# Layer 1's shared expert as a stream of its own units, and the table of expert tiles made inside its loop

## The chip, the core and the metric

The kernel runs on one core of a Trainium2 chip. The metric is device time in microseconds of one execution. Engines are TensorE (PE), VectorE (DVE), ScalarE (ACT), GpSimd (POOL) and SyncE (SP), each with its own instruction stream; semaphores order them.

## What is computed

8192 tokens of 128 numbers go through two layers, each a graph network and a mixture of experts with eight experts and the two best for each token. In layer 0 the graph network uses the eigenvectors of a normalised Laplacian. The change lies in the second half of layer 1, behind the graph network and its two batch norms:

```python
shared = gelu(x @ W1s + b1s) @ W2s + b2s            # 128 -> 512 -> 128, every token
rw = softmax(x @ Wr); topw, topi = top_k(rw, 2); topw = topw / sum(topw)
h = gelu(x @ W1p[e] + b1p[e])                        # the two chosen experts e
priv = h @ W2p[e] + b2p[e]
x_out = x_in + shared + sum over the two experts of topw * priv
```

where `x` is the layer norm of `x_in`.

## The kernel before, in words

The tokens are cut into 16 tiles of 512. The stage of the change is `gnn1_pe`, `gnn1_act`, `gnn1_dve` and `gnn1_pool` (lines 1547 to 1700): one loop of 23 steps (`A1_STEPS`) written out on each engine in program order. In step s these things happen for tile s or for tiles some steps back.

- Tile s: TensorE transposes the output of the graph network (t1, L1570), DVE adds it to X (L1667) and makes the sums of the layer norm (L990 to L995), ScalarE takes the root (L1632), DVE writes the normalised rows into the payload (L1676, L1678), and ScalarE copies them for the second send (L1636). DVE makes the input of the next tile's t1 ahead of that (`affine`, L1656).
- Tile s - 2: TensorE transposes the normalised rows (t2, L1580), ScalarE copies them to `x1` (L1626).
- Tile s - 3: the router's logits (L789).
- Routing of a group of two tiles: `choose` on DVE in odd steps (L801 to L825), an exp on ScalarE (L841), then in the next even step `count` on TensorE (L850, L851) and `place` on DVE (L860 to L877). GpSimd then sends the eight blocks of the group to their experts' rows in memory (L891). The last group is placed in step 20.
- Tile s - 6 (`LAG`): the shared expert. Four ups (128x512, L1554), four gelus (L1616), four downs into one bank (L1561), a drain on ScalarE (L1645), a transpose back one step later (L1601), an add into X on DVE (L1686). All eight matmuls of a tile, and the transpose of the tile before, stand in one step.

After the loop, TensorE's `totals` (L971) sums the counts (L975), DVE's `table` (L899) makes the table of expert tiles from them: the limits (L947), each tile's first row and expert, the slots of the second choices (`second_slots`, L969), an empty goal (L953). `totals` spreads the limits over the partitions (L978), and `table` ends with `real` (L956).

Then the experts run over 71 tiles (`NT`) of 256 rows. Tile j's rows are loaded by SP (L1205), turned on TensorE (L1347) and copied (L1266), its weights copied by DVE (L1255, L1256); four ups (L1362), four gelus (L1331), four downs (L1371); DVE adds the bias and multiplies with the gate (L1278, L1283). GpSimd has one queue for two things (`experts_pool`, L1211): 64 sends of the second choices (L891), and two scatters of each finished tile's rows (give-back, L1224). Give-back j stands behind every eight sends, then the give-backs of the other tiles follow. Tile 25 (`PURE`) is the first that SP loads only when all second sends have landed.

Biases for the experts (`b2p`) are loaded by SP over the shared expert's weights, so they wait for its last drain.

Of the kernel before, what the change touches and what calls it, by code (L numbers as in the profile page):

```python
# [763 lines left out]
class Router:  # L764
# [134 lines left out]
    def table(self, dve, own):  # L899
# [51 lines left out]
        if self.split:  # L951
            self.second_slots(own, count[:, E8:2 * E8], one_base, tb["f"][:, 0:E8], tb["look"])
        own.chain(V.memset(self.t["goal"], NOWHERE))  # L953
        dve.wait_ge(s("limit_row"), self.past("limit_row", 1))
        for h in range(2):
# [14 lines left out]

    def totals(self, pe):  # L971

        T, s = self.nc.tensor, self.s
        pe.wait_ge(s("carried"), self.past("carried", GROUPS))
        T.matmul(self.total, self.t["ones"], self.t["carry"][:, GROUPS, :], start=True,  # L975
                 stop=True).then_inc(s("total"), 1)
        pe.wait_ge(s("limits"), self.past("limits", 1))
        T.matmul(self.limit, self.t["ones"], self.t["tb"]["diag"][:, 0:NT], start=True,  # L978
                 stop=True).then_inc(s("limit_row"), 1)

# [354 lines left out]
def experts_pe(nc, pe, S, t, ps, layer):  # L1335
# [28 lines left out]
    def down(j, c):  # L1364
# [9 lines left out]
        ins.then_inc(s("down"), 1)  # L1374

    turn_in(0)
    for j in range(NT):
# [164 lines left out]

A1_STEPS = TILES + 7
LAG = 6


def gnn1_pe(nc, pe, S, t, ps, route):
    T = nc.tensor

    def up(i, c):  # L1550
        n = CH1 * i + c
        if n >= 2:
            pe.wait_ge(S("a1_hh"), n - 1)
        T.matmul(ps[2 + c % 2][:, :], t["WS"][:, c * P:(c + 1) * P], t["x1"][i % 5], start=True,  # L1554
                 stop=True).then_inc(S("a1_up"), 1)

    def down(i, c):
        pe.wait_ge(S("a1_hh"), CH1 * i + c + 1)
        if c == 0 and i >= 1:
            pe.wait_ge(S("a1_yt"), i)  # L1560
        T.matmul(ps[4][:, :], t["WS"][:, (CH1 + c) * P:(CH1 + c + 1) * P], t["sh"][c % 2], start=(c == 0),  # L1561
                 stop=(c == CH1 - 1)).then_inc(S("a1_down"), 1)

    for s in range(A1_STEPS):
        if s < TILES:
            pe.wait_ge(S("a1_gm"), s + 1)
            if s >= 1:
                pe.wait_ge(S("a1_xadd"), s)
            for q in range(PAIRS):
                ins = T.transpose(ps[0][:, q * P:(q + 1) * P], t["mgm"][s % 2][:, q * P:(q + 1) * P], t["ident"])  # L1570
            ins.then_inc(S("a1_t1"), 1)
        if s >= 6 and s % 2 == 0 and (s - 6) // 2 < GROUPS:
            route.count(pe, (s - 6) // 2)
        if 2 <= s < TILES + 2:
            i = s - 2
            pe.wait_ge(S("a1_xh"), i + 1)
            if i >= 1:
                pe.wait_ge(S("a1_xT"), i)
            for q in range(PAIRS):
                ins = T.transpose(ps[1][:, q * P:(q + 1) * P], t["pay"][0][:, i * PAIRS + q, 0:P], t["ident"])  # L1580
            ins.then_inc(S("a1_t2"), 1)
        i = s - LAG
        if 0 <= i < TILES:
            if i == 0:
                pe.wait_ge(S("w1_in"), 32)
            up(i, 0)
            up(i, 1)
        if 3 <= s < TILES + 3:
            pe.wait_ge(S("a1_xT"), s - 2)
            route.logits(pe, s - 3, t["x1"][(s - 3) % 5])  # L1590
        if 0 <= i < TILES:
            down(i, 0)
            up(i, 2)
            down(i, 1)
            up(i, 3)
        if 1 <= i <= TILES:
            pe.wait_ge(S("a1_yt"), i)
            if i >= 2:
                pe.wait_ge(S("a1_xsh"), i - 1)
            for q in range(PAIRS):  # L1600
                ins = T.transpose(ps[6][:, q * P:(q + 1) * P], t["syt"][:, q * P:(q + 1) * P], t["ident"])  # L1601
            ins.then_inc(S("a1_tb"), 1)
        if 0 <= i < TILES:
            down(i, 2)
            down(i, 3)


def gnn1_act(nc, act, S, t, ps, route):
    A = nc.scalar

    def gelu(i, c):
        n = CH1 * i + c
        act.wait_ge(S("a1_up"), n + 1)
        if n >= 2:
            act.wait_ge(S("a1_down"), n - 1)
        A.activation(t["sh"][c % 2], ps[2 + c % 2][:, :], ACT.Gelu,  # L1616
                     bias=t["WS"][:, 2 * CH1 * P + c:2 * CH1 * P + c + 1]).then_inc(S("a1_hh"), 1)

    for s in range(A1_STEPS):
        i = s - LAG  # L1620
        if 2 <= s < TILES + 2:
            j = s - 2
            act.wait_ge(S("a1_t2"), j + 1)
            if j >= 5:
                act.wait_ge(S("a1_up"), CH1 * (j - 4))
            A.copy(t["x1"][j % 5], ps[1][:, :]).then_inc(S("a1_xT"), 1)  # L1626
        if 0 <= i < TILES:
            gelu(i, 0)
            gelu(i, 1)
        if s < TILES:  # L1630
            act.wait_ge(S("a1_var"), s + 1)
            A.activation(t["sd"][:, 1, :], t["sd"][:, 0, :], ACT.Sqrt).then_inc(S("a1_root"), 1)  # L1632
        if 1 <= s <= TILES:
            act.wait_ge(S("a1_xh"), s)
            qs = slice((s - 1) * PAIRS, s * PAIRS)
            A.copy(t["pay"][1][:, qs, 0:P], t["pay"][0][:, qs, 0:P]).then_inc(S("a1_dup"), 1)  # L1636
        if s >= 5 and s % 2 == 1 and (s - 5) // 2 < GROUPS:
            route.exp(act, (s - 5) // 2)
        if 0 <= i < TILES:
            gelu(i, 2)  # L1640
            gelu(i, 3)
            act.wait_ge(S("a1_down"), CH1 * (i + 1))
            if i >= 1:
                act.wait_ge(S("a1_tb"), i)
            A.activation(t["syt"], ps[4][:, :], ACT.Identity,  # L1645
                         bias=t["WS"][:, 2 * CH1 * P + CH1:2 * CH1 * P + CH1 + 1]).then_inc(S("a1_yt"), 1)


def gnn1_dve(nc, dve, own, S, t, ps, route):
    V, X = nc.vector, t["X"]  # L1650

    def affine(T):

        if T >= 2:
            dve.wait_ge(S("a1_t1"), T - 1)
        V.tensor_scalar(t["mgm"][T % 2], t["OUT1"][:, T * TOK:(T + 1) * TOK], t["bn2"][:, 0, 0:1], t["bn2"][:, 1, 0:1],  # L1656
                        ALU.mult, ALU.add).then_inc(S("a1_gm"), 1)

    dve.wait_ge(S("bn2_ready"), 1)
    affine(0)  # L1660
    for s in range(A1_STEPS):
# [12 lines left out]
        if s < TILES:  # L1674
# [6 lines left out]
            dve.wait_ge(S("a1_xh"), s + 1)  # L1681
        i = s - LAG - 1
        if 0 <= i < TILES:
            xt = X[:, i * PAIRS:(i + 1) * PAIRS, :]
            dve.wait_ge(S("a1_tb"), i + 1)
            V.tensor_tensor(xt, xt, pairs(ps[6][:, :]), ALU.add).then_inc(S("a1_xsh"), 1)  # L1686

# [30 lines left out]
def build(nc, d, out, scratch):  # L1718

    with ExitStack() as ctx:  # L1720
# [45 lines left out]
        t["tb"]["v"] = r[:, 24 * E8 + P:24 * E8 + P + 1]  # L1766
        t["tb"]["cmp"] = U1[:, P:P + 3 * E8 * 32]
        free = P + 3 * E8 * 32
        t["second"], t["after"] = U1[:, free:free + N], U1[:, free + N:free + 2 * N]
        assert free + 2 * N <= WB[1]  # L1770
        t["tb"]["look"] = U1[:, WB[1] + P:WB[1] + P + TOK]
        t["bn"], t["mv"], t["sd"] = sb("bn", [P, PAIRS, 6]), sb("mv", [P, PAIRS, 2]), sb("sd", [P, 3, PAIRS])
# [11 lines left out]
        def take(n):  # L1784
            return room(work, n)
# [6 lines left out]
        t["yt"] = [room(PAY, TS).rearrange("p (h c) -> p h c", h=2) for _ in range(2)]  # L1792
        t["b2p"] = W[:, E8 * WB[1]:E8 * WB[1] + E8 * P]
        at[0] = 0
# [4 lines left out]
        t["mgm"] = [take(TOK) for _ in range(2)]  # L1799
        t["x1"] = [take(TOK) for _ in range(5)]  # L1800
        t["sh"] = [take(TOK) for _ in range(2)]
        t["syt"] = take(TOK)

# [29 lines left out]
        def _(sp):  # L1833
# [15 lines left out]
            sp.wait_ge(S("a1_t1"), TILES)  # L1849
            sp.wait_ge(S("a1_yt"), TILES)  # L1850
            sp.dma_start(t["b2p"], d["b2p"]).then_inc(S("b2p_in"), 16)
# [3 lines left out]
        @block.tensor  # L1855
        def _(pe):
            eig_tensor(nc, pe, S, E, C, m, ps)
            pe.wait_ge(S("kroute_in"), 16)
            gnn0_pe(nc, pe, S, E, t, ps, routes[0])
            routes[0].totals(pe)  # L1860
            experts_pe(nc, pe, S, views[0], ps, 0)
            mix_pe(nc, pe, S, t, ps)
            out_pe(nc, pe, S, t, ps)
            gnn1_pe(nc, pe, S, t, ps, routes[1])
            routes[1].totals(pe)
            experts_pe(nc, pe, S, views[1], ps, 1)

        @block.vector
        def _(dve):
# [8 lines left out]
            gnn0_dve(nc, dve, own, S, t, ps, routes[0])  # L1878
            routes[0].table(dve, own)
            experts_dve(nc, dve, own, S, views[0], ps, routes[0])  # L1880
            mix_dve(nc, dve, own, S, t)
# [3 lines left out]
            gnn1_dve(nc, dve, own, S, t, ps, routes[1])  # L1885
            routes[1].table(dve, own)
            experts_dve(nc, dve, own, S, views[1], ps, routes[1])
# [72 lines left out]
```

## Time and profile before

| | us |
|---|---|
| median of 3 runs | 1459.84 |
| lowest, highest | 1459.71, 1461.5 |
| the profiled execution | 1460.73 |
| its span, from the first to the last instruction | 1459.0 |
| TensorE's mean granted clock in it | 0.939 |

Busy in the span: PE 1096.0 us (75%), DVE 934.8 (64%), ACT 650.5 (45%), POOL 605.3 (41%). These shares are means over stages with different limits; the stage of the change begins at about 943.7 us and the experts of layer 1 at about 1139.7. In a row of a timeline the engine's idle time ahead of the instruction stands in brackets, with what ended it. A granted clock of 1.00 is 2.4 GHz, 0.50 is 1.2 GHz.

### The profile page before, as it was taken

To read this page: it belongs to the slowest core of one execution; us is meant where nothing else is said; L and a number is where in the kernel's file an instruction comes from. 1 tells how busy PE (TensorE), PEld (TensorE's weight loads), DVE (VectorE), ACT (ScalarE), POOL (GpSimd) and SP (SyncE) were. 2 spreads that over 40 slices of the span, in tenths; PEclk is the share of its full clock that TensorE was granted. 3 is DMA by queue.
4 is the path that set the end of the run, shared out by engine and by line. 5 is a ranking of instruction groups with operands and counts; after the bars stand their busy time and mean duration, and the time that the engine had idled before them with its cause. 6 is when DMAs were issued, how large, how long until landed. Compare 5 with 4: busy or idle time off the path is not lost. (4 is left out here: it accounts for less than half of the span.)

```text
span 1459.0 us, 23166 instructions
## 1 busy us (share of the span) xinstructions
PE 1096.0 (75%) x6172; PEld 886.0 (61%) x6172; DVE 934.8 (64%) x3416; ACT 650.5 (45%) x1813; POOL 605.3 (41%) x591
## 2 busy tenths in 40 slices
PE   3455577415876399899999566869999799799990
PEld 3444475313654288788888433355454698799990
DVE  5555578875888566566677565787752655456673
ACT  3777865501444022222222277547774244344440
POOL 3000000000245777777744600003444577777764
PEclk9999999999999599999999799869999899899995
DMA  9993000000001223222234410000000232222436
GB/s 229 425 429 153 1 1 0 1 0 1 14 32 37 63 77 81 74 81 78 78 112 125 168 78 1 0 6 25 30 30 31 82 84 78 83 87 83 142 108 230
DMA packets 59265, 125.45 MB, mean 86 GB/s; under 512 B 13132, under 2 KB 39636, under 8 KB 57600
## 3 DMA queue, kind: packets, MB, share of 16 engines
q0 software_dynamic: 20000, 73.21, 13.3%
q1 hardware_dynamic: 39136, 50.78, 13.1%
q8 instruction: 50, 0.82, 0.3%
q14 instruction: 79, 0.65, 0.2%
HBM read 50.77 MB, written 74.99 MB: 86 GB/s over the span
## 5 line engine op out<-in xcount | busy, mean ns | idle before, releaser
L891 POOL DMA_INDIRECT rows<-pay,slot x256 | 261.5, 1022 | 482.6 <-issue 431.7
L1224 POOL DMA_INDIRECT planes<-work,goal x284 | 299.9, 1056 | 131.2 <-issue 57.4
L1371 PE MATMUL bank<-pay 128*128 128x128 f32 (+1 forms) x1988 | 276.1, 280 | 0.0
L1371 PEld LDWEIGHTS bank<-pay 128*128 128x128 f32 (+1 forms) x1988 | 263.5, 193 | 10.4 <-DVE pay L1304 0.2
L1331 ACT ACTIVATE pay<-bank,pay 128x256 f32<-128x256 f32 x284 | 125.8, 474 | 167.9 <-PE bank L1362 167.9
L1327 ACT ACTIVATE pay<-bank 128x256 f32<-128x256 f32 (+1 forms) x213 | 81.4, 382 | 246.8 <-PE bank L1360 213.2
L1362 PE MATMUL bank<-pay 128*128 128x256 f32 x568 | 136.9, 385 | 2.1 <-DVE pay L1266 2.1
L1359 PE MATMUL bank<-pay 128*128 128x256 f32 (+1 forms) x426 | 128.9, 385 | 0.6 <-DVE pay L1266 0.6
L1360 PE MATMUL bank<-pay 128*128 128x256 f32 (+1 forms) x426 | 128.2, 383 | 0.0
L181 PE MATMUL bank<-consts,u 63*64 63x1 f32 (+61 forms) x372 | 60.4, 274 | 89.7 <-DVE u L167 88.9
L1304 DVE TENSOR_TENSOR pay<-pay,bank 128x256 f32<-128x256 f32 (+1 forms) x213 | 88.8, 417 | 59.5 <-PE bank L1371 30.8
L1256 DVE COPY pay<-wreg 128x1066 f32 (+1 forms) x142 | 103.5, 729 | 26.8 <-issue 26.8
L1362 PEld LDWEIGHTS bank<-pay 128*128 128x128 f32 x568 | 104.2, 194 | 14.0 <-DVE pay L1256 2.4
L181 PEld LDWEIGHTS bank<-consts,u 63*64 63x64 f32 (+61 forms) x372 | 51.2, 215 | 95.1 <-DVE u L167 94.1
L1360 PEld LDWEIGHTS bank<-pay 128*128 128x128 f32 (+1 forms) x426 | 76.8, 180 | 16.8
L1359 PEld LDWEIGHTS bank<-pay 128*128 128x128 f32 (+1 forms) x426 | 71.6, 181 | 11.3 <-issue 1.1
L1347 PE MATMUL bank<-consts,pay 128*128 128x128 f32 x284 | 55.7, 279 | 27.8 <-DMA pay<-rows 27.8
L1561 PE MATMUL bank<-work,wreg 128*128 128x512 f32 x128 | 65.3, 612 | 5.7 <-ACT work L1616 5.6
L1266 DVE COPY pay<-bank 128x256 f32<-128x256 f32 x142 | 59.5, 419 | 15.3 <-PE bank L1347 15.0
L1278 DVE TENSOR_TENSOR pay<-bank,pay 128x256 f32<-128x256 f32 x71 | 30.1, 424 | 57.9 <-PE bank L1371 57.8
L1554 PE MATMUL bank<-work,wreg 128*128 128x512 f32 x128 | 63.5, 598 | 0.0
L366 PE MATMUL bank<-u,consts 128*128 128x28 f32 (+1 forms) x192 | 54.5, 395 | 7.8 <-DVE u L301 5.6
(399 smaller groups left out, 1983.2 us busy)
## 6 DMA issues: line engine op xcount, KB each, us to landing
rows<-pay POOLq DMA_DIRECT2D x10, 3432.0 KB, 55.7
pay<-rows SPq DMA_DIRECT2D x142, 130.0 KB, 2.2
u<-planes SPq DMA_DIRECT2D x64, 256.0 KB, 3.5
planes<-work,goal POOLq DMA_INDIRECT x284
wreg<-in_w SPq DMA_DIRECT2D x1, 4264.0 KB, 24.7
wreg<-in_w SPq DMA_DIRECT2D x1, 4112.0 KB, 13.2
X<-in_x SPq DMA_DIRECT2D x2, 2048.0 KB, 20.0
rows<-pay,slot POOLq DMA_INDIRECT x256, 2.4
```

What stands on the lines that cost most here:

```text
L181: T.matmul(out, A[0:rows, col:col + 1].to_broadcast([rows, N]), rhs, start=True, stop=True).then_inc(hp, 1)
L891: return self.nc.gpsimd.indirect_dma_start(out=xs, out_offset=bass.IndirectOffsetOnAxis(ap=self.t["slot"][:, k, q:q + 1], axis=0), in_=sel ...
L1224: nc.gpsimd.indirect_dma_start(out=planes, out_offset=bass.IndirectOffsetOnAxis(ap=t["goal"][:, j * 2 + h:j * 2 + h + 1], axis=0), in_=t[" ...
L1256: V.tensor_copy(t["wst"][j % 2][:, 0:WB[layer]], W[:, bass.ds(expert * WB[layer], WB[layer])]).then_inc(s("w"), 1)
L1304: V.tensor_tensor(t["hh"][c][0:w, :], t["hs"][c][0:w, :], ps[c][0:w, TS:2 * TS], ALU.mult).then_inc(s("hh"), 1)
L1327: A.activation(t["hs"][c][0:w, :], ps[c][0:w, 0:TS], ACT.Silu).then_inc(s("hs"), 1)
L1331: A.activation(t["hh"][c], ps[c][:, 0:TS], ACT.Gelu, bias=t["wst"][j % 2][:, 2 * CH1 * P + c:2 * CH1 * P + c + 1]).then_inc(s("hh"), 1)
L1359: T.matmul(ps[c][0:n, 0:TS], w[:, a:a + n], x, start=True, stop=True)
L1360: T.matmul(ps[c][0:n, TS:2 * TS], w[:, HID0 + a:HID0 + a + n], x, start=True, stop=True).then_inc(s("up"), 1)
L1362: T.matmul(ps[c][:, 0:TS], w[:, c * P:(c + 1) * P], x, start=True, stop=True).then_inc(s("up"), 1)
L1371: ins = T.matmul(ps[4 + j % 2][:, h * P:(h + 1) * P], t["hh"][c][0:n, h * P:(h + 1) * P], t["wst"][j % 2][0:n, at + c * P:at + (c + 1) * P ...
L1561: T.matmul(ps[4][:, :], t["WS"][:, (CH1 + c) * P:(CH1 + c + 1) * P], t["sh"][c % 2], start=(c == 0), stop=(c == CH1 - 1)).then_inc(S("a1_d ...
```

## The change

The eight matmuls of the shared expert of a tile become eight units with a fixed order: up 0, up 1, down 0, up 2, down 1, up 3, down 2, down 3 (k = 0 to 7). The 128 units of all tiles form one stream, of which each step from step 3 on takes the next six (`RATE`), two ahead of the logits and four behind them. The loop has 25 steps. The transpose back of the tile before stands ahead of k = 2, the drain ahead of k = 0. DVE adds a transposed tile at the end of the step after that of its transpose.

`totals` and `table` are each cut in two. In step 20 TensorE sums the counts and DVE makes the table; in step 22 TensorE spreads the limits; in step 23 DVE makes `real`. In DVE's step 20 the table stands ahead of the adds of shared tiles. Layer 0 calls the parts one after the other, as before.

`x1` gets a buffer for each tile (in the room of the graph network's output), the gelu's output four and the drain's output two. The table's working space moves to another region, and `b2p` to one that is free when the first scatter has landed, for which SP now waits. Ahead of the first expert tile TensorE waits for the last shared add.

```diff
-A1_STEPS = TILES + 7
-LAG = 6
+RATE = 6
+UNITS = 2 * CH1 * TILES
+A1_STEPS = 3 + -(-UNITS // RATE)
+LAST_PLACED = 2 * GROUPS + 4
+
+
+def units(s):
+
+    return range(max(0, RATE * (s - 3)), min(UNITS, max(0, RATE * (s - 2))))
+
+
+def unit(n):
+
+    i, k = divmod(n, 2 * CH1)
+    return i, k, k in (0, 1, 3, 5), (0, 1, 0, 2, 1, 3, 2, 3)[k]
...
 def gnn1_pe(nc, pe, S, t, ps, route):
...
+    def back(i):
+        pe.wait_ge(S("a1_yt"), i + 1)
+        if i >= 1:
+            pe.wait_ge(S("a1_xsh"), i)
+        for q in range(PAIRS):
+            ins = T.transpose(ps[6][:, q * P:(q + 1) * P], t["syt"][i % 2][:, q * P:(q + 1) * P], t["ident"])
+        ins.then_inc(S("a1_tb"), 1)
+
+    def shared(n):
+        i, k, rising, c = unit(n)
...
+        if k == 2 and i >= 1:
+            back(i - 1)
+        if rising:
+            up(i, c)
+        else:
+            down(i, c)
...
+        if s == LAST_PLACED:
+            route.sum_counts(pe)
+        if s == LAST_PLACED + 2:
+            route.spread_limits(pe)
...
+        todo = units(s)
+        for n in todo[:2]:
+            shared(n)
         if 3 <= s < TILES + 3:
             pe.wait_ge(S("a1_xT"), s - 2)
-            route.logits(pe, s - 3, t["x1"][(s - 3) % 5])
+            route.logits(pe, s - 3, t["x1"][s - 3])
+        for n in todo[2:]:
+            shared(n)
+    back(TILES - 1)
...
 def gnn1_act(nc, act, S, t, ps, route):
...
+    def shared(n):
+        i, k, rising, c = unit(n)
+        if k == 0 and i >= 1:
+            out(i - 1)
+        if rising:
+            gelu(i, c)
...
 def gnn1_dve(nc, dve, own, S, t, ps, route):
...
-        i = s - LAG - 1
-        if 0 <= i < TILES:
-            xt = X[:, i * PAIRS:(i + 1) * PAIRS, :]
-            dve.wait_ge(S("a1_tb"), i + 1)
-            V.tensor_tensor(xt, xt, pairs(ps[6][:, :]), ALU.add).then_inc(S("a1_xsh"), 1)
+        if s == LAST_PLACED:
+            route.table(dve, own)
+        if s == LAST_PLACED + 3:
+            route.real_rows(dve, own)
+        for n in units(s - 1):
+            i, k, rising, c = unit(n)
+            if k == 2 and i >= 1:
+                add_shared(i - 1)
...
 def experts_pe(nc, pe, S, t, ps, layer):
...
+    if layer == 1:
+        pe.wait_ge(S("a1_xsh"), TILES)
     turn_in(0)
...
         @block.sync
...
             sp.wait_ge(S("a1_t1"), TILES)
-            sp.wait_ge(S("a1_yt"), TILES)
+            routes[1].all_sent(sp)
             sp.dma_start(t["b2p"], d["b2p"]).then_inc(S("b2p_in"), 16)
```

## Rows read from the trace of the kernel before

**Rows 1.** The page, its head: the span of the profiled execution

```profile
span 1459.0 us, 23166 instructions
```

**Rows 2.** Chain of waits in order of time: start us, us, what

```profile
1243.57 2.37 DMA rows<-pay,slot
```

**Rows 3.** Timeline of POOL: start us, us, line, operation, tiles, count, [idle before <-releaser]

```profile
1140.02 0.98 POOL L891 DMA_INDIRECT rows<-pay,slot  x1 [13.93 <-DVE slot L969]
...
1150.82 1.28 POOL L1224 DMA_INDIRECT planes<-work,goal  x1 [0.33 <-issue]
```

**Rows 4.** Timeline of PE: end of the shared expert, first tiles, tile 25

```profile
1129.64 0.66 PE L1601 MATMUL bank<-consts,work 128*128 128x128 f32 x4 [0.78 <-ACT work L1645]
...
1136.54 0.70 PE L978 MATMUL bank<-tb,consts 128*128 128x71 f32 x2 [6.11 <-DVE tb L947]
...
1142.42 3.75 PE L1362 MATMUL bank<-pay 128*128 128x256 f32 x8 [2.07 <-DVE pay L1266]
...
1148.87 1.89 PE L1362 MATMUL bank<-pay 128*128 128x256 f32 x8
...
1249.21 0.69 PE L1347 MATMUL bank<-consts,pay 128*128 128x128 f32 x2 [12.18 <-DMA pay<-rows]
```

**Rows 5.** Timeline of DVE: the table's first and last, expert tiles 0 and 1

```profile
1130.94 0.16 DVE L919 TENSOR_TENSOR tb<-bank,kroute 128x8 f32<-128x8 f32 x1
...
1139.20 0.18 DVE L953 MEMSET goal<- 128x142 int32 x1
...
1141.04 0.23 DVE L1255 COPY pay<-wreg 128x128 f32 x1 [1.00 <-DVE real L956]
...
1153.26 0.43 DVE L1283 TENSOR_TENSOR work<-pay 128x256 f32<-128x256 f32 x1
```

**Rows 6.** Timeline of PE: steps 3, 7, 8 and 15 of the loop

```profile
955.04 1.09 PE L1570 MATMUL bank<-consts,work 128*128 128x128 f32 x4 [2.36 <-DVE X L1667]
...
985.08 0.60 PE L1570 MATMUL bank<-consts,work 128*128 128x128 f32 x4
...
988.22 1.03 PE L789 MATMUL bank<-small,work 128*128 128x8 f32 x8 [0.38 <-DVE rt L801]
...
997.31 1.88 PE L1554 MATMUL bank<-work,wreg 128*128 128x512 f32 x4
999.03 0.95 PE L789 MATMUL bank<-small,work 128*128 128x8 f32 x8
...
1068.00 0.60 PE L1570 MATMUL bank<-consts,work 128*128 128x128 f32 x4
```

**Rows 7.** Timeline of DVE: step 7, and `place` in step 8

```profile
987.85 0.22 DVE L801 COPY rt<-bank 128x64 f32<-128x64 f32 x1
...
992.61 0.18 DVE L1676 RECIPROCAL sd<-sd 128x4 f32<-128x4 f32 x1
...
993.98 0.69 DVE L1686 TENSOR_TENSOR X<-X,bank 128x512 f32<-128x512 f32 x1
...
998.75 0.22 DVE L860 TENSOR_TENSOR rt<-bank,rt 128x64 f32<-128x64 f32 x1
```

**Rows 8.** Timeline of ACT: step 7 and the first gelu of step 8

```profile
988.58 1.28 ACT L1632 ACT_TABLE_LOAD   x1
989.88 0.21 ACT L1632 ACTIVATE sd<-sd 128x4 f32<-128x4 f32 x1
...
990.61 1.28 ACT L841 ACT_TABLE_LOAD   x1
...
993.43 1.26 ACT L1616 ACTIVATE work<-bank,wreg 128x512 f32<-128x512 f32 x2
...
998.38 0.69 ACT L1616 ACTIVATE work<-bank,wreg 128x512 f32<-128x512 f32 x1 [0.28 <-PE bank L1554]
```

**Rows 9.** Windows: stretch, length, busy of PE PEld DVE ACT POOL, PEclk, DMA, GB/s

```profile
1134.00:1135.00 1.00, 0.00 (x0) 0.00 (x0) 0.86 (x6) 0.00 (x0) 0.00 (x0) 0.59 0.00 0
...
1253.00:1254.00 1.00, 1.00 (x4) 0.79 (x4) 0.58 (x2) 0.47 (x1) 0.69 (x2) 0.68 0.01 0
```

More of the change, by code:

```diff
@@ L953, in table, with real_rows @@
         own.chain(V.memset(self.t["goal"], NOWHERE))
+    def real_rows(self, dve, own):
+        V, K, s = self.nc.vector, self.K, self.s
         dve.wait_ge(s("limit_row"), self.past("limit_row", 1))
@@ L969, in second_slots, with sum_counts, spread_limits @@
         V.tensor_tensor(self.t["slot"][:, 1, :], second, self.t["after"], ALU.add).then_inc(self.s("second"), 1)
-    def totals(self, pe):
-        T, s = self.nc.tensor, self.s
+    def sum_counts(self, pe):
+        s = self.s
         pe.wait_ge(s("carried"), self.past("carried", GROUPS))
-        T.matmul(self.total, self.t["ones"], self.t["carry"][:, GROUPS, :], start=True,
-                 stop=True).then_inc(s("total"), 1)
+        self.nc.tensor.matmul(self.total, self.t["ones"], self.t["carry"][:, GROUPS, :], start=True,
+                              stop=True).then_inc(s("total"), 1)
+    def spread_limits(self, pe):
+        s = self.s
         pe.wait_ge(s("limits"), self.past("limits", 1))
-        T.matmul(self.limit, self.t["ones"], self.t["tb"]["diag"][:, 0:NT], start=True,
-                 stop=True).then_inc(s("limit_row"), 1)
+        self.nc.tensor.matmul(self.limit, self.t["ones"], self.t["tb"]["diag"][:, 0:NT], start=True,
+                              stop=True).then_inc(s("limit_row"), 1)
 def pairs(ap):
@@ L1553, in up @@
             pe.wait_ge(S("a1_hh"), n - 1)
-        T.matmul(ps[2 + c % 2][:, :], t["WS"][:, c * P:(c + 1) * P], t["x1"][i % 5], start=True,
+        T.matmul(ps[2 + c % 2][:, :], t["WS"][:, c * P:(c + 1) * P], t["x1"][i], start=True,
                  stop=True).then_inc(S("a1_up"), 1)
@@ L1560, in down @@
             pe.wait_ge(S("a1_yt"), i)
-        T.matmul(ps[4][:, :], t["WS"][:, (CH1 + c) * P:(CH1 + c + 1) * P], t["sh"][c % 2], start=(c == 0),
+        T.matmul(ps[4][:, :], t["WS"][:, (CH1 + c) * P:(CH1 + c + 1) * P], t["sh"][c], start=(c == 0),
                  stop=(c == CH1 - 1)).then_inc(S("a1_down"), 1)
+    def back(i):
[7 more added lines that the diff above has]
+        i, k, rising, c = unit(n)
+        if n == 0:
+            pe.wait_ge(S("w1_in"), 32)
+        if k == 2 and i >= 1:
[4 more added lines that the diff above has]
+            down(i, c)
     for s in range(A1_STEPS):
@@ L1581, in gnn1_pe @@
             ins.then_inc(S("a1_t2"), 1)
-        i = s - LAG
-        if 0 <= i < TILES:
[L1584 to L1587, printed above, removed]
+        todo = units(s)
+        for n in todo[:2]:
+            shared(n)
         if 3 <= s < TILES + 3:
             pe.wait_ge(S("a1_xT"), s - 2)
-            route.logits(pe, s - 3, t["x1"][(s - 3) % 5])
[L1591 to L1605, printed above, removed]
+            route.logits(pe, s - 3, t["x1"][s - 3])
+        for n in todo[2:]:
+            shared(n)
+    back(TILES - 1)
 def gnn1_act(nc, act, S, t, ps, route):
@@ L1613, in gelu, with out @@
         act.wait_ge(S("a1_up"), n + 1)
-        if n >= 2:
-            act.wait_ge(S("a1_down"), n - 1)
-        A.activation(t["sh"][c % 2], ps[2 + c % 2][:, :], ACT.Gelu,
+        if n >= CH1:
+            act.wait_ge(S("a1_down"), n - CH1 + 1)
+        A.activation(t["sh"][c], ps[2 + c % 2][:, :], ACT.Gelu,
                      bias=t["WS"][:, 2 * CH1 * P + c:2 * CH1 * P + c + 1]).then_inc(S("a1_hh"), 1)
+    def out(i):
+        act.wait_ge(S("a1_down"), CH1 * (i + 1))
+        if i >= 2:
+            act.wait_ge(S("a1_tb"), i - 1)
+        A.activation(t["syt"][i % 2], ps[4][:, :], ACT.Identity,
+                     bias=t["WS"][:, 2 * CH1 * P + CH1:2 * CH1 * P + CH1 + 1]).then_inc(S("a1_yt"), 1)
+    def shared(n):
[4 more added lines that the diff above has]
+            gelu(i, c)
     for s in range(A1_STEPS):
-        i = s - LAG
         if 2 <= s < TILES + 2:
@@ L1623, in gnn1_act @@
             act.wait_ge(S("a1_t2"), j + 1)
[L1624 to L1629, printed above, removed]
+            A.copy(t["x1"][j], ps[1][:, :]).then_inc(S("a1_xT"), 1)
+        todo = units(s)
+        for n in todo[:2]:
+            shared(n)
         if s < TILES:
@@ L1638, in gnn1_act @@
             route.exp(act, (s - 5) // 2)
[L1639 to L1646, printed above, removed]
+        for n in todo[2:]:
+            shared(n)
+    out(TILES - 1)
 def gnn1_dve(nc, dve, own, S, t, ps, route):
@@ L1657, in affine, with add_shared @@
                         ALU.mult, ALU.add).then_inc(S("a1_gm"), 1)
+    def add_shared(i):
+        xt = X[:, i * PAIRS:(i + 1) * PAIRS, :]
+        dve.wait_ge(S("a1_tb"), i + 1)
+        V.tensor_tensor(xt, xt, pairs(ps[6][:, :]), ALU.add).then_inc(S("a1_xsh"), 1)
     dve.wait_ge(S("bn2_ready"), 1)
@@ L1681, in gnn1_dve @@
             dve.wait_ge(S("a1_xh"), s + 1)
-        i = s - LAG - 1
-        if 0 <= i < TILES:
-            xt = X[:, i * PAIRS:(i + 1) * PAIRS, :]
-            dve.wait_ge(S("a1_tb"), i + 1)
-            V.tensor_tensor(xt, xt, pairs(ps[6][:, :]), ALU.add).then_inc(S("a1_xsh"), 1)
+        if s == LAST_PLACED:
[6 more added lines that the diff above has]
+                add_shared(i - 1)
+    for n in units(A1_STEPS - 1):
+        i, k, rising, c = unit(n)
+        if k == 2:
+            add_shared(i - 1)
+    add_shared(TILES - 1)
 def gnn1_pool(nc, pool, S, t, route, xs):
@@ L1766, in build @@
         t["tb"]["v"] = r[:, 24 * E8 + P:24 * E8 + P + 1]
[L1767 to L1771, printed above, removed]
         t["bn"], t["mv"], t["sd"] = sb("bn", [P, PAIRS, 6]), sb("mv", [P, PAIRS, 2]), sb("sd", [P, 3, PAIRS])
@@ L1792, in build @@
         t["yt"] = [room(PAY, TS).rearrange("p (h c) -> p h c", h=2) for _ in range(2)]
-        t["b2p"] = W[:, E8 * WB[1]:E8 * WB[1] + E8 * P]
+        t["b2p"] = room(PAY, E8 * P)
         at[0] = 0
@@ L1799, in build @@
         t["mgm"] = [take(TOK) for _ in range(2)]
-        t["x1"] = [take(TOK) for _ in range(5)]
-        t["sh"] = [take(TOK) for _ in range(2)]
-        t["syt"] = take(TOK)
+        t["sh"] = [take(TOK) for _ in range(CH1)]
+        t["syt"] = [take(TOK) for _ in range(2)]
+        t["x1"] = [U1[:, T * TOK:(T + 1) * TOK] for T in range(TILES)]
+        t["tb"]["cmp"] = take(3 * E8 * 32)
+        t["tb"]["look"] = t["tb"]["cmp"][:, 0:TOK]
+        t["second"], t["after"] = take(N), take(N)
         u = [U1[:, k * TOK:(k + 1) * TOK] for k in range(16)]
@@ L1859, in _ @@
             gnn0_pe(nc, pe, S, E, t, ps, routes[0])
-            routes[0].totals(pe)
+            routes[0].sum_counts(pe)
+            routes[0].spread_limits(pe)
             experts_pe(nc, pe, S, views[0], ps, 0)
@@ L1864, in _ @@
             gnn1_pe(nc, pe, S, t, ps, routes[1])
-            routes[1].totals(pe)
             experts_pe(nc, pe, S, views[1], ps, 1)
@@ L1879, in _ @@
             routes[0].table(dve, own)
+            routes[0].real_rows(dve, own)
             experts_dve(nc, dve, own, S, views[0], ps, routes[0])
@@ L1885, in _ @@
             gnn1_dve(nc, dve, own, S, t, ps, routes[1])
-            routes[1].table(dve, own)
             experts_dve(nc, dve, own, S, views[1], ps, routes[1])
```

## The prediction, written before the change was run

> **What bounds the kernel now.** I began at the end of the chain of waits and went back [rows 1, 2]. From 1249.21 us on [rows 4], TensorE's expert tiles follow each other nearly to the end of the span (1459.0 us), and nothing there is touched. Tile 25 is the first that may hold rows of the second scatter, and it waited 12.18 us, until GpSimd's last send at 1243.57 us had landed and its rows were loaded. So the question is when that send is issued. The GpSimd timeline [rows 3] shows the queue: it starts the second scatter at 1140.02, when DVE delivers the second slots, sends eight, and then comes give-back 0 at 1150.82, which needs the output of expert tile 0. From there to the last send it runs without a hole, 92.75 us. **Every microsecond by which give-back 0 moves is a microsecond of the span.** An earlier scatter is worth only its first eight sends, since give-back 0 stands behind them in order.
>
> Give-back 0 follows from tile 0, whose first matmul starts at 1142.42 [rows 4], and that from the end of the shared expert (its last back transpose at 1129.64) and the table (1130.94 to 1139.38 on DVE, [rows 5]). The change pulls the table forward and lets the shared expert end later. I therefore follow the new order up to give-back 0.
>
> **The prices.** "t" is the start of the transposes t1 in a step [rows 6]. A unit (one 128x512 up or down) takes 0.86 us: two of them from 997.31 to 999.03. t1, t2 and a back transpose take 0.44 each, logits 0.81, count 0.45. In a step with `choose`, DVE begins it at t + 2.77, the logits start at t + 3.14, the reciprocal comes 4.76 after `choose` began, and the add of a shared tile 1.37 later [rows 6, 7]. In the other steps `place` begins at t + 2.76 and lasts 1.3 [rows 7]. The add lasts 0.69, and with 0.14 for its signal (the copy of `choose` ended 0.15 before the logits that it let go, 988.22) the transposes behind it start 0.83 after it. On ScalarE, a gelu starts 1.06 after its unit [rows 6, 8], the function behind a table load starts 1.30 after the load, and a sqrt with the copy behind it holds the engine 0.73; a down can start 0.74 after the gelu that it needs (0.69 and its signal) [rows 8].
>
> Before, eight steps from 985.08 to 1068.00 took 82.92 us [rows 6]: 10.37 us a step with 8 units.
>
> **The steps after.** The new loop has 6 units a step, so the position in a tile repeats every 4 steps: A (s = 3, 7, 11, ...) starts at k = 0, then B at 6, C at 4, D at 2. What decides is the back transpose `back(i)` ahead of k = 2. It uses one bank, so it waits until DVE has added tile i-1, and that add is written at the END of DVE's step after its own transpose. In A this is the very step that TensorE is in:
> - A: t1, t2, two ups and the logits are done at 4.02. `back` waits for the add at 2.77 + 4.76 + 1.37 = 8.90, so it starts at 9.73: TensorE idles 5.7 us. Then 0.44 and four units: 13.61.
> - B: `place` begins at 13.61 + 2.76 = 16.37, the add at 19.07, `back` at 19.90; the first down waits for a gelu behind a sqrt, two copies and a table load (19.73), starts at 20.47, and one more unit follows: 22.19.
> - C has no `back`; its logits end at 4.02 and four units follow: 7.46.
> - D: `back` waits for C's add again (9.73 from C's t1), and its last down for a gelu behind two table loads: 17.71.
> Four steps take 22.19 + 17.71 = 39.9 us, 9.98 a step, for 24 units instead of 32.
>
> The start: s = 3 still begins at 955.04 [rows 6]. I take 17.9 for s = 3 and 4 (an estimate: half clock until about 961, no `choose` yet, and B's wait for ScalarE), and bound it by 15 and 22. So s = 5 starts at 973.0, s = 7 at 990.7, and s = 15 at 990.7 + 2 x 39.9 = 1070.5 (before: 1068.00). Units done by then are 72 in both: the early start is used up.
>
> From s = 15 (as zero): A ends at 13.61; s = 16 and 17 are matmuls alone (20.9, 27.3); s = 18 waits a little for gelus (34.7); in s = 19 `back` waits for `choose` once more (37.0) and four units end at 40.9; s = 20 has count, `sum_counts` and four units: 45.0. Here is the second place: the next `back` needs the add of tile 11, and DVE has that add BEHIND the table. `place` from 41.6, table from 42.9, 8.44 us long [rows 5], add at 51.4, `back` at 52.2. Beside the table run only those four units, and TensorE idles 7.2 us. Then 22 units (18.9), three backs (1.3), `spread_limits` (0.3), half clock at first (2.2, below) and short waits for gelus (0.2): 75.1. Drain, last transpose and add: about 2.5, then 0.69 to its end and the 1.0 before L1255 and 1.38 from there to tile 0's first matmul, as in [rows 4, 5]: first matmul at 80.0. A tile at full clock has its last DVE step 4.4 after that (1148.87 to 1153.26, [rows 4, 5]) and it takes 0.45, so with a signal give-back 0 comes at 85.1: 1070.5 + 85.1 = 1155.6, against 1150.82. **Order alone: +4.8 us.** In it, what the change removes is counted: after the shared expert no table and no half clock in tile 0.
>
> **The clock.** Before, TensorE stood 6.11 us (to 1136.54, [rows 4]) and its granted clock fell to half (1.2 GHz) in 1134 to 1135, some 4 us into the gap [rows 9]; after the 12.18 us gap it came back 4.4 us after the restart at 1249.21 [rows 4, 9]. The trace has no gap of 5.7 us. The price of one in A lies between 0 (no fall) and 2.1 (4.4 us at half speed, of which back, down and most of up are made). It is nearest to the 6.11 one and longer than the 4 us in which that fell, so I take 2.1 for each of s = 7, 11 and 15: **+6.3 us**.
>
> The Trainium skill speaks against this change here: its page "TensorE: Matmul & The Clock Gate", section "HAM oscillation — how this bites in real kernels", says that a loop whose every pass makes TensorE wait pays for the return of the clock in every pass and not once. That is my value; without it the sum would be the first rival's. A second rule meets rows that contradict it: from a load to the function behind it pass 1.30 us (988.58 to 989.88, [rows 8]). The page "ScalarE: Activation LUTs", section "What ACT_TABLE_LOAD costs", adds a drain and comes to 2.66 us for each switch; by it B and D would be some 2.7 us longer each, and the time about 1487. The row decides.
>
> **Other edits.** `b2p` now waits for the first scatter instead of the last drain: it goes at about 1133 and lands long before tile 0, so nothing. The eight sends of the second scatter run from about 1131 to 1141, into idle GpSimd time, worth nothing as give-back 0 is then late. The extra copies of x1, sh and syt cost no instruction; the same units, gelus and table loads are issued. Layer 0's split of `totals` and `table` issues the same instructions in the same order: nothing.
>
> **Sum.** 1459.0 + 4.8 + 6.3 = 1470.1 us of span. The profiled execution took 1460.73, 1.73 more than its span, and the median of the runs is 0.89 below that: 1470.1 + 1.73 - 0.89 = 1470.9, say 1471.
>
> **Rivals.**
> 1. The clock doesn't fall in A: 1471 - 6.3 = 1464.6. For it: the gap is a little shorter than any whose fall a row shows.
> 2. FASTER: TensorE is not held by the adds, so that B's and A's waits vanish. Then A + B is about as long as C + D (17.7), s = 15 starts 2 x 4.5 = 9 us sooner, its own 5.7 us wait is gone, short of 0.9 of gelu waits, and no A gap lowers the clock (6.3): 1471 - 20 = 1451. This decides once the add of the previous tile is done before TensorE comes to `back`; with 1.6 us left of the 5.7 us wait the time would equal today's. Against it: DVE's instructions stand in a fixed order and the add is behind `choose`.
> 3. The change doesn't do what it says: the stream does not run on beside the table but stops at `back(12)`. That is part of my sum (7.2 idle and 2.2 of clock); if it did run on, about 9 less: 1462.
> 4. Slower still: half clock lasts into B, or s = 3 and 4 reach 22: +4 to +8, 1475 to 1479.
>
> **How the numbers follow.** Forecast 0.46, rival 1 0.20, rival 2 0.16, rival 3's other end 0.06, rival 4 0.12. About 0.2% (2.9 us) is what a measurement can tell. Faster is rival 2: 0.16. Same: rival 3's 0.06 and the low end of rival 1, 0.06: 0.12. Slower: 0.72. The range must reach past rival 1 and 3 to the upper part of rival 2 and over rival 4: 1456 to 1479; outside lie most of rival 2 and a little above. The slower cases alone lie in 1463 to 1479.
>
> **What would show it.** Right: in every step s = 7, 11, 15 TensorE idles 5 to 6 us with the shared add on DVE as the releaser, with half clock after it; s = 15 starts at 1070 to 1077; the table starts near 1119 and TensorE idles about 7 us beside it; GpSimd's second scatter stops after eight sends until about 1162, and its last send comes some 92.75 after that. Wrong: steps near 8.8 us, or a back transpose that doesn't wait in A, or a clock of 1.00 after those gaps.

## The result, and the profile after

The changed kernel is slower: 1473.67 us (median; 1472.24 to 1475.14) against 1459.78, a ratio of 1.0093 with a 95% interval of 1.0081 to 1.0104. Forecast was 1471. The profiled execution took 1472.45 us, with this span:

```profile
span 1470.7 us, 23159 instructions
```

TensorE's timeline after (columns as in [rows 3]). L1612 is t1, L1592 the back transpose, L1584 a down, L1370 an up of the experts, L1355 the turning of an expert tile:

```profile
953.86 1.09 PE L1612 MATMUL bank<-consts,work 128*128 128x128 f32 x4 [2.36 <-DVE X L1709]
...
970.77 0.60 PE L1612 MATMUL bank<-consts,work 128*128 128x128 f32 x4
...
988.60 0.60 PE L1612 MATMUL bank<-consts,work 128*128 128x128 f32 x4
...
998.32 1.09 PE L1592 MATMUL bank<-consts,work 128*128 128x128 f32 x4 [5.56 <-DVE X L1699]
...
1004.01 0.60 PE L1612 MATMUL bank<-consts,work 128*128 128x128 f32 x4
...
1012.61 0.60 PE L1612 MATMUL bank<-consts,work 128*128 128x128 f32 x4
...
1030.44 0.60 PE L1612 MATMUL bank<-consts,work 128*128 128x128 f32 x4
...
1071.83 0.60 PE L1612 MATMUL bank<-consts,work 128*128 128x128 f32 x4
...
1127.16 1.09 PE L1592 MATMUL bank<-consts,work 128*128 128x128 f32 x4 [7.12 <-DVE X L1699]
...
1151.28 0.66 PE L1592 MATMUL bank<-consts,work 128*128 128x128 f32 x4 [0.78 <-ACT work L1654]
...
1154.43 2.66 PE L1370 MATMUL bank<-pay 128*128 128x256 f32 x8 [1.27 <-DVE pay L1274]
...
1260.16 0.69 PE L1355 MATMUL bank<-consts,pay 128*128 128x128 f32 x2 [12.10 <-DMA pay<-rows]
```

These answer to [rows 4, 6]. Step 7 starts at 988.60 and step 8 at 1004.01; in between TensorE stands 5.56 us until DVE's add (L1699) has freed the bank. The same gap stands in steps 11 and 15. Steps 7 and 8 together take 1012.61 - 988.60 = 24.0 us, steps 9 and 10 take 17.8. Beside the table it stands 7.12 us, again for L1699. Tile 0's first up comes at 1154.43 (before: 1142.42), and tile 25 still waits 12.1 us. The last back transpose is at 1151.28 (before: 1129.64).

What DVE did meanwhile, in step 7 and from the table on (answers to [rows 5, 7]; L1699 is the shared add):

```profile
991.36 0.22 DVE L801 COPY rt<-bank 128x64 f32<-128x64 f32 x1
...
996.12 0.18 DVE L1718 RECIPROCAL sd<-sd 128x4 f32<-128x4 f32 x1
...
997.49 0.69 DVE L1699 TENSOR_TENSOR X<-X,bank 128x512 f32<-128x512 f32 x1
...
1117.86 0.17 DVE L919 TENSOR_TENSOR tb<-bank,kroute 128x8 f32<-128x8 f32 x1
...
1126.11 0.18 DVE L953 MEMSET goal<- 128x142 int32 x1
1126.32 0.69 DVE L1699 TENSOR_TENSOR X<-X,bank 128x512 f32<-128x512 f32 x1
```

DVE is busy all the time. The add in step 7 stands behind `choose` and the normalised rows, the one of step 20 behind the table's 8.4 us; 0.8 us after the start of each add, the back transpose starts.

GpSimd's queue (answers to [rows 3]); L891 are the sends, L1232 the give-backs:

```profile
1138.48 0.98 POOL L891 DMA_INDIRECT rows<-pay,slot  x1 [0.30 <-issue]
1161.82 1.25 POOL L1232 DMA_INDIRECT planes<-work,goal  x1 [22.36 <-DVE work L1291]
...
1254.58 0.98 POOL L891 DMA_INDIRECT rows<-pay,slot  x1 [0.30 <-issue]
```

The eighth second send goes out at 1138.48, when before the first did at 1140.02. Then the queue stands 22.36 us at give-back 0 for tile 0's output. From give-back 0 to the last send it takes 1254.58 - 1161.82 = 92.76 us, as before (92.75).

TensorE's waits between 943 and 1300 us, first after, then before (what waited <- for what: us in total, times, longest):

```profile
PE bank L1592 <- DVE X L1699: 27.3, 10, 7.1
PE bank L1355 <- DMA pay<-rows: 12.1, 1, 12.1
```

```profile
PE bank L1347 <- DMA pay<-rows: 14.6, 2, 12.2
PE bank L978 <- DVE tb L947: 6.1, 1, 6.1
```

The 6.1 us for the limits are gone, and 27.3 us for a shared add have come, which the kernel before doesn't have at all.

### The profile page after: what moved, and what is told of

It reads as the page before. It is cut to its first block and busy times, and to the rows that moved or that the text cites. A ratio compares the mean times of both kernels' runs of the same rounds, so it can differ in the third digit from the quotient of the medians.

```text
span 1470.7 us, 23159 instructions
## 1 busy us (share of the span) xinstructions
PE 1097.3 (75%) x6172; PEld 883.6 (60%) x6172; DVE 934.6 (64%) x3416; ACT 657.0 (45%) x1819; POOL 605.8 (41%) x591
## 5 line engine op out<-in xcount | busy, mean ns | idle before, releaser
L891 POOL DMA_INDIRECT rows<-pay,slot x256 | 261.8, 1023 | 471.5 <-issue 428.4
L1232 POOL DMA_INDIRECT planes<-work,goal x284 | 300.1, 1057 | 154.0 <-DVE work L1291 76.9
L1370 PE MATMUL bank<-pay 128*128 128x256 f32 x568 | 135.9, 383 | 1.3 <-DVE pay L1274 1.3
L1264 DVE COPY pay<-wreg 128x1066 f32 (+1 forms) x142 | 103.2, 727 | 26.9 <-issue 26.9
L1370 PEld LDWEIGHTS bank<-pay 128*128 128x128 f32 x568 | 103.5, 192 | 12.7 <-DVE pay L1264 1.5
L1368 PEld LDWEIGHTS bank<-pay 128*128 128x128 f32 (+1 forms) x426 | 76.8, 180 | 16.9 <-issue 0.2
L1355 PE MATMUL bank<-consts,pay 128*128 128x128 f32 x284 | 55.4, 278 | 27.0 <-DMA pay<-rows 26.2
L1584 PE MATMUL bank<-work,wreg 128*128 128x512 f32 x128 | 69.8, 643 | 4.7 <-ACT work L1647 4.7
L1647 ACT ACTIVATE work<-bank,wreg 128x512 f32<-128x512 f32 x64 | 43.0, 686 | 58.7 <-PE bank L1577 58.4
L1577 PE MATMUL bank<-u,wreg 128*128 128x512 f32 x128 | 66.5, 623 | 0.0
```

Of the source, the lines that this page charges most:

```text
L891: return self.nc.gpsimd.indirect_dma_start(out=xs, out_offset=bass.IndirectOffsetOnAxis(ap=self.t["slot"][:, k, q:q + 1], axis=0), in_=sel ...
L1232: nc.gpsimd.indirect_dma_start(out=planes, out_offset=bass.IndirectOffsetOnAxis(ap=t["goal"][:, j * 2 + h:j * 2 + h + 1], axis=0), in_=t[" ...
L1264: V.tensor_copy(t["wst"][j % 2][:, 0:WB[layer]], W[:, bass.ds(expert * WB[layer], WB[layer])]).then_inc(s("w"), 1)
L1355: ins = T.transpose(ps[6][:, h * P:(h + 1) * P], t["xin"][j % 4][:, h * ROW:h * ROW + P], t["ident"])
L1368: T.matmul(ps[c][0:n, TS:2 * TS], w[:, HID0 + a:HID0 + a + n], x, start=True, stop=True).then_inc(s("up"), 1)
L1370: T.matmul(ps[c][:, 0:TS], w[:, c * P:(c + 1) * P], x, start=True, stop=True).then_inc(s("up"), 1)
```

## The experiments

All are edits of the changed kernel, except e6. Each ratio is against the kernel before on the same chip. On the three chips used the kernel before took 1460.35 (e1 to e4), 1460.11 (e5 to e8) and 1459.58 us (e9), beside the changed kernel 1459.78; so a difference against the changed kernel's 1473.67 is uncertain by some 0.6 us for the chip alone.

| run | median us | ratio, 95% interval |
|---|---|---|
| e1 add before table | 1461.95 | 1.0016 (1.0006 to 1.0025) |
| e2 adds first, but in step 20 | 1449.35 | 0.9924 (0.9907 to 0.9940) |
| e3 adds first | 1439.67 | 0.9858 (0.9835 to 0.9882) |
| e4 TensorE kept busy in the gaps | 1466.93 | 1.0046 (1.0029 to 1.0062) |
| e5 24 sends first | 1458.65 | 0.9986 (0.9977 to 0.9996) |
| e6 kernel before, 24 sends first | 1454.98 | 0.9967 (0.9956 to 0.9978) |
| e7 e3 and e5 together | 1428.13 | 0.9780 (0.9763 to 0.9798) |
| e8 table behind the loop | 1474.25 | 1.0091 (1.0073 to 1.0108) |
| e9 TensorE kept busy ahead of tile 0 | 1470.58 | 1.0077 (1.0061 to 1.0094) |

**e1: the add ahead of the table.**

```diff
-        if s == LAST_PLACED:
-            route.table(dve, own)
         if s == LAST_PLACED + 3:
             route.real_rows(dve, own)
         for n in units(s - 1):
...
                 add_shared(i - 1)
+        if s == LAST_PLACED:
+            route.table(dve, own)
```

> The changed kernel with one swap: in DVE's step 20 the shared adds stand ahead of the table instead of behind it. Theory (the back transpose of step 20 is held by an add that waits behind the table): TensorE's 7.1 us gap at 1120 to 1127 and the half clock after it (2.2) go, tile 0 starts about 9.3 us sooner, give-back 0 with it, and the time falls from 1473.7 to about 1464.4. Rival (the stage is long because the stream moves only 6 units a step, whatever the order of the adds): the gap moves elsewhere and the time stays at 1473 to 1474.

1461.95, 11.7 less than the changed kernel (1464.4 had been expected). TensorE, then DVE and GpSimd in this run:

```profile
1071.16 0.60 PE L1612 MATMUL bank<-consts,work 128*128 128x128 f32 x4
...
1117.56 1.88 PE L1577 MATMUL bank<-u,wreg 128*128 128x512 f32 x4
1119.28 0.60 PE L1592 MATMUL bank<-consts,work 128*128 128x128 f32 x4
```

```profile
1117.27 0.69 DVE L1699 TENSOR_TENSOR X<-X,bank 128x512 f32<-128x512 f32 x1
1117.87 0.16 DVE L919 TENSOR_TENSOR tb<-bank,kroute 128x8 f32<-128x8 f32 x1
```

```profile
1152.00 1.25 POOL L1232 DMA_INDIRECT planes<-work,goal  x1 [13.75 <-DVE work L1291]
```

Now the stream does run on beside the table, with no gap. From step 15's t1 (1071.16) to give-back 0 (1152.00) pass 80.8 us instead of 90.0, so the stage gives 9.2, as expected. Of the rest of the 11.7, the two profiled spans show 0.7 before step 15 and 0.8 behind give-back 0; what is left is how the profiled executions lie to their medians.

**e2 and e3: the adds ahead of `choose` and `place`.** e3 moves the loop over `units(s - 1)` up in every step; e2 leaves it where it was in step 20.

```diff
+        for n in units(s - 1):
+            i, k, rising, c = unit(n)
+            if k == 2 and i >= 1:
+                add_shared(i - 1)
         if s >= 5 and s % 2 == 1 and (s - 5) // 2 < GROUPS:
             route.choose(dve, own, (s - 5) // 2)
...
-        for n in units(s - 1):
-            i, k, rising, c = unit(n)
-            if k == 2 and i >= 1:
-                add_shared(i - 1)
```

> The changed kernel with the shared add ahead of choose and place in every DVE step but step 20, where it stays behind the table. Theory: the 5.6 us gaps of TensorE in steps 7, 11 and 15 go, with the half clock behind them (2.1 each); two steps A and B then take about 17.8 us like C and D, some 6 less, three times: about -18 us, 1455.5. The 7.1 us gap beside the table stays. Rival (6 units a step, or ScalarE's table loads, set the pace): steps A and B stay at 23 to 24 us and the time within 2 us of 1473.7.

> The changed kernel with the shared add ahead of choose, place and the table in every DVE step. Theory: both gains add up, about -27 us: 1446.5, which is faster than the kernel before; give-back 0 at about 1134. Rival (GpSimd's earlier second scatter or the pace of 6 units sets the end): less than half of it, 1460 or more.

1449.35 and 1439.67 (four runs of e3, from 1437.2 to 1443.4): 24.3 and 34.0 less than the changed kernel, more than the 18 and 27 expected. Step 7 of e3 on TensorE:

```profile
987.67 0.60 PE L1612 MATMUL bank<-consts,work 128*128 128x128 f32 x4
...
991.39 1.03 PE L789 MATMUL bank<-small,u 128*128 128x8 f32 x8 [0.96 <-DVE rt L801]
992.27 0.63 PE L1592 MATMUL bank<-consts,work 128*128 128x128 f32 x4
...
996.18 0.60 PE L1612 MATMUL bank<-consts,work 128*128 128x128 f32 x4
```

The back transpose follows the logits at once; the add costs 0.6 us ahead of the logits instead. Steps 7 and 8 take 17.4 us instead of 24.0, with the same six units a step. That refutes the rival that six units a step or ScalarE's table loads set the pace of the changed kernel. I had priced such a pair at 6 us less; in e3 it was 6.6 in the first (steps 7 and 8), 6.2 in the second (11 and 12) and 7.9 in the last (15 and 16). Behind the gap of step 15 the half clock had cost most (see e4), and no root follows there any more. In e2 give-back 0 comes 22.2 us sooner, so some 2 of its 24.3 lie behind it and in how the profiled executions lie to their medians. e3 against e2 is the step of the table once more: 9.7.

**e4: the clock in the gaps.**

```diff
+        if s in (7, 11, 15):
+            for _ in range(20):
+                T.matmul(ps[7][:, 256:256 + P], t["ident"], t["ones"], start=True, stop=True)
         for n in todo[2:]:
             shared(n)
```

> The changed kernel with 20 matmuls of 128x128 on constants into an unused part of a PSUM bank, put ahead of the four late units in steps 7, 11 and 15 (some 4.3 us of TensorE work inside the 5.6 us gap; their result is not used). The waits stay as they are. Theory that the clock falls in these gaps and costs 2.1 us in each: granted clock 1.00 behind them, time -6.3 us: 1467.4. Rival (the clock costs nothing here since the step is bound by DVE and ScalarE): 1473 to 1474.

1466.93, 6.7 less. Windows (columns as in [rows 9]) in and behind the gap of step 7, first of the changed kernel, then of e4; last e4's timeline of TensorE in steps 7 and 8:

```profile
995.00:996.00 1.00, 0.00 (x0) 0.00 (x0) 0.93 (x4) 0.97 (x3) 0.15 (x1) 0.57 0.20 67
...
998.00:1000.00 2.00, 1.68 (x5) 1.25 (x6) 0.63 (x2) 0.00 (x0) 0.00 (x0) 0.50 0.05 8
```

```profile
998.00:1000.00 2.00, 1.00 (x8) 0.74 (x7) 1.52 (x4) 0.00 (x0) 0.00 (x0) 1.00 0.00 0
```

```profile
989.52 0.60 PE L1612 MATMUL bank<-consts,work 128*128 128x128 f32 x4
...
999.25 0.63 PE L1592 MATMUL bank<-consts,work 128*128 128x128 f32 x4 [1.00 <-DVE X L1702]
...
1003.15 0.60 PE L1612 MATMUL bank<-consts,work 128*128 128x128 f32 x4
```

The wait is the same (in e4 the back transpose still starts 9.7 us after t1), only the clock behind it differs. From t1 to the first matmul of the next step, step 7 takes 13.6 us instead of 15.4, step 11 13.6 instead of 15.0, and step 15 13.7 instead of 16.5. The three gaps cost 1.8, 1.3 and 2.8 us, together 5.9. The rule of the Trainium skill ("TensorE: Matmul & The Clock Gate", section "HAM oscillation — how this bites in real kernels"), that each pass pays anew, agrees with this: three gaps, three prices.

**e5 to e7: GpSimd's queue.**

```diff
-            if q % EACH == EACH - 1:
+            if q % EACH == EACH - 1 and (layer == 0 or q >= 3 * EACH - 1):
                 give_back(j)
```

> The changed kernel with GpSimd's give-backs of layer 1 beginning behind 24 second sends instead of 8. Theory (GpSimd stands 22.4 us at give-back 0, because tile 0's output comes late, and tile 25 waits 12.1 us for the last send): 16 more sends run in that time, the last send comes some 25 us sooner, TensorE doesn't wait at tile 25 any more and keeps its full clock there: -12.1 - 2.2 = 1459.4. Rival (TensorE's own tiles or the ring of outputs end last anyway): within 2 us of 1473.7.

> The kernel before with the same edit of GpSimd's queue. Theory: there GpSimd is never idle between its first second send and its last; only three pairs of give-backs (2.57 us each) move behind the last send, so it comes 7 to 8 us sooner and tile 25 still waits some 4 to 5 us: 1459.8 - 7.3 = 1452.5. Rival (the second scatter is not what tile 25 waits for): no change.

> The changed kernel with the shared adds ahead of choose, place and table, and with the give-backs beginning behind 24 sends. Theory: from 1439.7 the 12.0 us wait at tile 25 and the half clock behind it go too: 1425.5. Rival (once the wait at tile 25 is gone, another one, the ring or the last planes, takes its place): 1433 to 1440.

e5: 1458.65, 15.0 less (1459.4 had been expected), and tile 25 no longer waits. First GpSimd's timeline in e5, with give-back 0 and the last send; then TensorE's timeline in e6, with the turning of tile 25:

```profile
1161.65 1.25 POOL L1232 DMA_INDIRECT planes<-work,goal  x1 [1.88 <-DVE work L1291]
...
1227.93 0.98 POOL L891 DMA_INDIRECT rows<-pay,slot  x1 [0.30 <-issue]
```

```profile
1242.55 0.69 PE L1347 MATMUL bank<-consts,pay 128*128 128x128 f32 x2 [8.63 <-DMA pay<-rows]
```

In e5 the sends fill the time in which the queue stood, and the last goes out at 1227.93 instead of 1254.58. So the early table was worth something after all, in another queue: the order of GpSimd's queue had kept it from counting. The time falls by 15.0 and not by 26.7, as tile 25 had only 12.1 us and the half clock behind them to give back. With the same queue the changed kernel is still 3.7 us slower than the kernel before (e6), since TensorE still waits 27.4 us for its adds.

e6 gave 5.1 less and not 7.3. I had counted three pairs of give-backs that move behind the last send, and there are two (seven stood ahead of it, now five), 5.1 at 2.57 each. The trace shows a little less: from the first second send to the last pass 99.16 us instead of 103.55, and tile 25 still waits 8.63 us, where I had expected 4 to 5.

e7 gives 1428.13: 2.2% faster than the kernel before, and 26.9 us faster than e6, which has the same queue. I had expected 1425.5. Nothing took the place of the wait at tile 25.

**e8: the table behind the loop**, as before, with the stream and its adds as changed.

```diff
-        if s == LAST_PLACED:
-            route.table(dve, own)
-        if s == LAST_PLACED + 3:
-            route.real_rows(dve, own)
...
     add_shared(TILES - 1)
+    route.table(dve, own)
+    route.real_rows(dve, own)
```

> The changed kernel with the sums, the table and the spread of limits behind the loop, as in the kernel before; stream, order of units and adds as changed. My theory: the early table gains next to nothing, as TensorE stands beside it; without it the 7.1 us gap and the half clock behind it go (9.3), while table and limits come back behind the last add (8.5 and some 3 for limits, real and the half clock in tile 0): within 3 us of 1473.7. Rival (the table is hidden by the stream as the change means it to be): 8 us more, 1482.

TensorE's sums and its spread of the limits move behind the loop in the same way.

1474.25, the same as the changed kernel within the runs' spread. The second half of the change, the table inside the loop, gains nothing as written: what it takes from the end it gives back as TensorE's gap. From step 15's t1 to give-back 0 pass 90.8 us, against 90.0 in the changed kernel.

**e9: the clock of tile 0.**

```diff
     if layer == 1:
+        idle_work(4)
         pe.wait_ge(S("a1_xsh"), TILES)
     turn_in(0)
+    if layer == 1:
+        idle_work(5)
```

Each `idle_work` is that number of the matmuls of e4.

> The changed kernel with four matmuls of 128x128 on constants behind the last back transpose and five behind the turning of expert tile 0 (an unused part of a PSUM bank, the result is not used). Theory (expert tile 0 runs at half clock because TensorE does little between the shared expert and its first up, and give-back 0 is late by that): granted clock 1.00 through tile 0, give-back 0 some 5.1 us behind its first matmul instead of 7.4, time -2.3 us: 1471.4. Rival (the clock of tile 0 makes no difference to give-back 0): 1473 to 1474.

1470.58, 3.1 less, where 2.3 had been expected. Tile 0's ups and the give-back behind them, in e9:

```profile
1155.03 1.97 PE L1370 MATMUL bank<-pay 128*128 128x256 f32 x8 [0.16 <-DVE pay L1274]
```

```profile
1160.77 1.25 POOL L1232 DMA_INDIRECT planes<-work,goal  x1 [20.73 <-DVE work L1291]
```

5.7 us from the first up to the give-back, instead of 7.4, at a granted clock of 1.00 from 1150 to 1160. So tile 0's clock is worth 1.7 us. The profiled executions are 1.9 apart; the rest of the 3.1 is the 1.2 by which that of the changed kernel lies below its median.

## Why the prediction was right, and where it was not

- **Give-back 0 sets the end.** It does so by its place in the queue: behind it the sends took 92.76 us, as before. In e5 give-back 0 comes as late as ever (1161.65), but the last send comes 66.3 us behind it, and the time falls by 15.0. So what the end waits for is the last send, and "every microsecond" holds for the queue as written.
- **A's back transpose waits for an add at the end of the same DVE step.** Forecast 5.7 us of idle time in steps 7, 11 and 15, measured 5.56, 5.56 and 5.55; e2 took the cause away and the gaps went.
- **The table ahead of the add.** Forecast 7.2, measured 7.12; e1 took it away. The stream ran on beside the table for four units only, as the order of the instructions had said.
- **The pace.** C and D were forecast at 17.7 and took 17.8; A and B with the clock at 24.3 and took 24.0 and 23.6. A table load cost what its row had said: in step 7 of the changed kernel 1.29 us pass from the load's start to the function behind it (992.10 to 993.39).
- **The clock in A.** This was the choice between two ends, 0 and 2.1 for each gap. The gaps did cost, 1.8, 1.3 and 2.8, so that the 6.3 for all three met 5.9 in the traces (6.7 in the medians). The single prices were off by up to 0.8 and the sum only by 0.4, which is partly luck.
- **The early scatter alone is worth nothing.** Right for the kernel as changed (give-back 0 behind eight sends), and e5 shows why.

Two terms missed, and they nearly cancelled. The start (s = 3 and 4) was put at 17.9 us and took 970.77 - 953.86 = 16.9. Its half clock was to last until about 961, but full clock was back from 958 on:

```profile
956.00:957.00 1.00, 1.00 (x2) 0.34 (x1) 0.96 (x5) 0.98 (x2) 0.00 (x0) 0.50 0.00 0
957.00:958.00 1.00, 1.00 (x3) 0.46 (x2) 1.00 (x2) 0.99 (x2) 0.00 (x0) 0.71 0.00 0
958.00:959.00 1.00, 1.00 (x9) 0.76 (x8) 0.93 (x6) 0.96 (x2) 0.00 (x0) 1.00 0.00 0
```

With the 1.2 us by which that execution came earlier to step 3, and 0.6 by which steps 5 to 14 were shorter, step 15 began at 1071.83 and not at 1074.7. And the prediction said that tile 0 would run at full clock: from its first up to give-back 0 passed 1161.82 - 1154.43 = 7.4 us, not 5.1. e9 shows that 1.7 of the 2.3 was the clock. The other 0.6 stands behind DVE's last step of the tile: in the changed kernel as in e9, give-back 0 starts some 0.85 us after that step's end, where the prediction left some 0.25 for a signal. From step 15 to tile 0 it took 0.5 longer than forecast: 1.0 up to the back transpose behind the table (0.7 of it the half clock of step 15) and 0.3 from there to the last unit, less some 0.8 from the last unit to tile 0. (The terms that the forecast names for this last piece, 2.5, 0.69, 1.0 and 1.38, add up to 5.6 and not to the 4.9 that it used.) So it is luck that give-back 0 stood within 0.1 us of the forecast 1161.9: 2.8 too long met 2.3 and 0.5 too short.

The time itself lies 2.7 us above the forecast. I had carried over that the profiled execution of the kernel before lay 0.9 above its median; that of the changed kernel lies 1.2 below, which is 2.1 of the 2.7. The other 0.6 is in the span, 1470.7 for 1470.1: from tile 25 to the end it took 0.75 longer than before.

Of the rivals, that the clock stays up (1464.6) fell by the windows, and the faster one (1451) by the gaps. Its condition, the add done before TensorE comes to the back transpose, is what e2 made true: 1449.35. That the stream runs on beside the table (1462) fell by the 7.12 us, and e1, which made it run on, took 1461.95. For the slower one (1475 to 1479), the half clock was over before step 8 began (granted 1.00 from 1002 to 1004), and the start was shorter, not longer.

## What to carry to other kernels

When a stage becomes a stream that "runs on", look for what frees its buffers, and where that instruction stands in its own engine's order: here a 0.69 us add behind 8.4 us of table, and behind 6.1 us of `choose` and normalising, stopped an engine that had work. Moving the four lines of the add turned a change that cost 13.9 us into one that gains 20.7 (e3, against the kernel before on its chip). And an earlier producer counts only if the consumer's queue holds nothing in front of it that is late.

## What had not been expected of the hardware

The granted clock of TensorE fell here with no long gap. Between the last back transpose and tile 0 the changed kernel's longest wait is 1.3 us, yet in the first ups the clock went to half (columns as in [rows 9]):

```profile
1152.00:1154.00 2.00, 0.44 (x2) 0.20 (x2) 1.61 (x5) 0.00 (x0) 0.00 (x0) 1.00 0.00 0
1154.00:1155.00 1.00, 0.57 (x3) 0.55 (x4) 1.00 (x4) 0.00 (x0) 0.00 (x0) 1.00 0.00 0
1155.00:1156.00 1.00, 1.00 (x5) 0.85 (x4) 0.09 (x2) 0.86 (x2) 0.00 (x0) 0.78 0.00 0
1156.00:1157.00 1.00, 1.00 (x4) 0.79 (x3) 0.00 (x0) 0.52 (x2) 0.00 (x0) 0.50 0.00 0
```

It also differs where TensorE's order is the same: e3 and e7 issue the same instructions on TensorE, and tile 0's ups took 3.75 us in e3 and 1.97 in e7:

```profile
1122.25 3.75 PE L1370 MATMUL bank<-pay 128*128 128x256 f32 x8 [1.27 <-DVE pay L1274]
```

```profile
1121.67 1.97 PE L1370 MATMUL bank<-pay 128*128 128x256 f32 x8 [1.27 <-DVE pay L1274]
```

The two differ in GpSimd's queue, which was sending at that time in e7 and stood in e3. What decides between the two was not tried.
